# Edge places handed to the scatter in SBUF, and three row norms computed inside the stages that update the rows

## What was changed

Places and index fields stay in SBUF, and the scatter reads them there; a chunk then needs one load and not three. The block of a node comes from a multiplication and a shift, the place from one reduction. Only the last group of each tile and the possible unused groups are padded, not the whole list. Six scatters run in the first stage, 24 in the first norm, 50 in the node tables and 250 in the mixer (before: 0, 18, 46, 266). `RowNorm` does a norm in two halves of five tiles inside the output layer, the combine and the output projection; the output layer loads x in five parts, and the projection turns its input tile by tile.

```diff
                 if scatter is not None:
-                    scatter.begin(pool)
-                    scatter.run(pool, 0, NODES_FROM)
+                    scatter.run(pool, EARLY, NODES_FROM)
...
-NODES_FROM, MIX_FROM = 18, 64
+EARLY, NODES_FROM, MIX_FROM = 6, 30, 80
...
-                sp.wait_ge(done, 1)
-                sp.dma_start(meta.rearrange("(p f) c -> p f c", f=EF), fields[:, :, :]).then_inc(saved, 16)
-                sp.dma_start(slots.rearrange("(p f) -> p f", f=EF), slot[:, :]).then_inc(saved, 16)
-                sp.wait_ge(saved, 32)
...
-                scatter.start(pool)
+                pool.memset(within[:, :], 1.0).then_inc(masked, 1)
+                pool.wait_ge(masked, 1)
+                pool.affine_select(out=within[:, :], in_=within[:, :], compare_op=ALU.is_ge, fill=0.0,
+                                   base=0, pattern=[[-16, 8]], channel_multiplier=1).then_inc(masked, 1)
+                pool.wait_ge(masked, 2)
+                pool.affine_select(out=within[:, :], in_=within[:, :], compare_op=ALU.is_ge, fill=0.0,
+                                   base=15, pattern=[[16, 8]], channel_multiplier=-1).then_inc(masked, 1)
+                scatter.start(pool, pad)
+                pool.wait_ge(listed, 1)
+                scatter.fill(pool, pad, fill_rows)
+                pool.wait_ge(done, 1)
+                scatter.run(pool, 0, EARLY)
...
-                dve.tensor_copy(fields[:, :, 0], d[:, :])
-                dve.tensor_copy(fields[:, :, 1], ids[:, 1, :])
+                link(dve.tensor_scalar(block_i[:, 0, :], d[:, :], 1049.0, None, ALU.mult))
+                link(dve.tensor_single_scalar(block_i[:, 1, :], block_i[:, 0, :], 17, ALU.logical_shift_right))
+                link(dve.tensor_copy(block_n[:, :], block_i[:, 1, :]))
                 for b in range(TILES):
-                    last = dve.tensor_scalar(rank[:, b, :], d[:, :], float(b * P), None, ALU.is_ge)
-                link(last)
-                for b in range(TILES):
-                    last = dve.scalar_tensor_tensor(inside[:, b, :], d[:, :], float((b + 1) * P), rank[:, b, :],
-                                                    ALU.is_lt, ALU.mult)
+                    last = dve.tensor_scalar(inside[:, b, :], block_n[:, :], float(b), None, ALU.is_equal)
...
-                for b in range(TILES):
-                    link(dve.scalar_tensor_tensor(d[:, :], inside[:, b, :], float(-P * b), d[:, :],
-                                                  ALU.mult, ALU.add))
-                link(dve.tensor_copy(fields[:, :, 2], d[:, :]))
+                dve.tensor_copy(fields[:, :, 0], d[:, :])
+                dve.tensor_copy(fields[:, :, 1], ids[:, 1, :])
+                link(dve.scalar_tensor_tensor(fields[:, :, 2], block_n[:, :], -float(P), d[:, :], ALU.mult, ALU.add))
...
+                link(dve.tensor_tensor(picked[:, :], within[:, :], small[:, 1, 0:8], ALU.mult))
+                link(dve.tensor_reduce(fill_f[:, 1:2], picked[:, :], AX.X, ALU.add))
+                link(dve.tensor_tensor(picked[:, 0:2], within[:, 0:2], small[:, 1, 8:10], ALU.mult))
+                link(dve.tensor_reduce(fill_f[:, 2:3], picked[:, 0:2], AX.X, ALU.add))
+                link(dve.tensor_scalar(fill_f[:, 3:5], fill_f[:, 1:3], 1.0, 16.0, ALU.subtract, ALU.mult))
+                link(dve.tensor_scalar(fill_f[:, 1:3], fill_f[:, 3:5], fill_f[:, 0:1], 0.0, ALU.add, ALU.max))
+                dve.tensor_copy(fill_rows[:, :], fill_f[:, 1:3]).then_inc(listed, 1)
...
+                for b in range(TILES):
+                    last = dve.scalar_tensor_tensor(inside[:, b, :], rank[:, b, :], small[0:P, 3, b:b + 1], inside[:, b, :],
+                                                    ALU.add, ALU.mult)
+                link(last)
+                link(dve.tensor_reduce(place[:, :], inside.rearrange("p b f -> p f b"), AX.X, ALU.add))
+                dve.tensor_scalar(slot[:, :], place[:, :], -1.0, None, ALU.add).then_inc(done, 1)
...
-                link(dve.memset(place[:, :], -1.0))
-                for b in range(TILES):
-                    link(dve.scalar_tensor_tensor(term[:, :], rank[:, b, :], small[0:P, 3, b:b + 1], inside[:, b, :],
-                                                  ALU.add, ALU.mult))
-                    link(dve.tensor_tensor(place[:, :], place[:, :], term[:, :], ALU.add))
-                link(dve.tensor_copy(slot[:, :], place[:, :]))
...
+class RowNorm:
...
+    def add_stats(self, dve, t):
+        dve.bn_stats(self.stats[:, t, :], self.x[:, t, :]).then_inc(self.measured, 1)
+    def gather(self, dve, h):
+        part = slice(h * self.HALF, (h + 1) * self.HALF)
+        dve.wait_ge(self.measured, (h + 1) * self.HALF)
+        for t in range(part.start, part.stop):
+            dve.bn_aggr(self.mean_var[:, t, :], self.stats[:, t, :]).then_inc(self.gathered, 1)
+        dve.wait_ge(self.gathered, part.stop)
+        dve.tensor_scalar(self.var[:, part], self.mean_var[:, part, 1], LN_EPS, None, ALU.add).then_inc(self.lifted, 1)
+        dve.wait_ge(self.lifted, h + 1)
+        dve.reciprocal(self.inv_var[:, part], self.var[:, part]).then_inc(self.inverted, 1)
+    def root(self, act, h):
+        part = slice(h * self.HALF, (h + 1) * self.HALF)
+        act.wait_ge(self.inverted, h + 1)
+        act.activation(self.rstd[:, part], self.inv_var[:, part], ACT.Sqrt).then_inc(self.rooted, 1)
+    def scale(self, dve, h):
+        dve.wait_ge(self.rooted, h + 1)
+        for t in range(h * self.HALF, (h + 1) * self.HALF):
+            dve.tensor_scalar(self.xn[:, t, :], self.x[:, t, :], self.mean_var[:, t, 0:1], self.rstd[:, t:t + 1],
+                              ALU.subtract, ALU.mult).then_inc(self.normed, 1)
+    def turn_tile(self, pe, t):
+        pe.wait_ge(self.normed, t + 1)
+        if t >= 2:
+            pe.wait_ge(self.kept, t - 1)
+        for c in range(KD):
+            last = pe.transpose(self.turn[:, t % 2, c * P:(c + 1) * P], self.xn[:, t, c * 128:(c + 1) * 128],
+                                self.k.ident[0:P, 0:P])
+        last.then_inc(self.turned, 1)
+    def keep(self, act, t):
+        act.wait_ge(self.turned, t + 1)
+        act.activation(self.xT[:, :, t * P:(t + 1) * P],
+                       self.turn[:, t % 2, 0:KD * P].rearrange("p (c n) -> p c n", c=KD), ACT.Copy).then_inc(self.kept, 1)
+    def store(self, sp, copies, stored):
+        for t in range(0, TILES, 2):
+            for dram in copies:
+                sp.wait_ge(self.normed, t + 2)
+                for part in PARTS:
+                    sp.dma_start(tiles_of(dram)[part, t:t + 2, :], self.xn[part, t:t + 2, :]).then_inc(stored, 16)
...
 class Ahead:
...
+        self.fields = s.sb("fields", [P, EF, 4])
+        self.slot = s.sb("slot", [P, EF], I32)
...
-    def start(self, pool):
-        pool.memset(self.pad[:, :, :], 0.0).then_inc(self.pad_set, 1)
+        self.pieces = records.rearrange("(p f) c -> p (f c)", f=FILL)
+        self.source = w["edges"].rearrange("(p f) c -> p f c", f=EF)
+    def start(self, pool, pad):
+        self.load(pool, 0)
+        pool.memset(pad[:, :, :], 0.0).then_inc(self.pad_set, 1)
         pool.wait_ge(self.pad_set, 1)
-        pool.memset(self.pad[:, :, 38], -1.0).then_inc(self.pad_set, 1)
+        pool.memset(pad[:, :, 38], -1.0).then_inc(self.pad_set, 1)
         pool.wait_ge(self.pad_set, 2)
-        per = GROUPS * GROUP // 128
-        places = self.records.rearrange("(p f) c -> p f c", f=per)
-        for q in range(per // 36):
-            pool.dma_start(places[:, q * 36:(q + 1) * 36, :], self.pad[:, :, :]).then_inc(self.padded, 16)
-        pool.wait_ge(self.padded, 16 * (per // 36))
...
+        per = GROUP // FILL
+        rows = pad.rearrange("p f c -> p (f c)")
+        for a in range((GROUPS - LAST) * per, GROUPS * per, 128):
+            e = min(a + 128, GROUPS * per)
+            pool.dma_start(self.pieces[a:e, :], rows[0:e - a, :]).then_inc(self.padded, 16)
+        pool.wait_ge(self.padded, 32)
+    def fill(self, pool, pad, fill_rows):
+        for q, count in enumerate((128, (TILES - 8) * 16)):
+            pool.indirect_dma_start(out=self.pieces, out_offset=bass.IndirectOffsetOnAxis(
+                ap=fill_rows[0:count, q:q + 1], axis=0),
+                in_=pad.rearrange("p f c -> p (f c)")[0:count, :], in_offset=None).then_inc(self.padded, 16)
+        pool.wait_ge(self.padded, 64)
...
-        for out_, in_ in zip((self.rec[:, b, :, :], self.met[:, b, :, :], self.plc[:, b, :]), self.sources):
-            pool.dma_start(out_, in_[:, c * ECH:(c + 1) * ECH]).then_inc(self.edges_in[b], 16)
+        pool.dma_start(self.rec[:, b, :, :], self.source[:, c * ECH:(c + 1) * ECH]).then_inc(self.edges_in[b], 16)
...
             if f == 0:
-                pool.wait_ge(self.edges_in[b], 48 * (c // 2 + 1))
-                pool.tensor_copy(self.rec[:, b, :, 36:40], self.met[:, b, :, :]).then_inc(self.merged, 1)
+                pool.wait_ge(self.edges_in[b], 16 * (c // 2 + 1))
```

(178 more changed lines are left out.)

62 lines of the change are left out of this document (18 added, 44 removed).

## The program it belongs to

```python
# x 1250x512; 41250 edges (src, dst), sorted by dst; layernorm without coefficients
edge_index = jnp.stack([src, dst])
xn = _layernorm(x)
x = x + _L0_gnn_ref(xn, edge_attr_4, edge_attr_32, edge_index, ...) + _L0_mix_ref(xn[None], ...)[0]
x = x + _L0_ffn_ref(_layernorm(x)[None], ...)[0]        # 64 experts, top 2, and a shared one
xn = _layernorm(x)
x = x + _L1_gnn_ref(xn, edge_index, ...) + _L1_mix_ref(xn[None], ...)[0]
x = x + _L1_ffn_ref(_layernorm(x)[None], ...)[0]        # switch: 16 experts, top 1
...
# the end of _L0_gnn_ref: messages summed over the edges of a node, then a linear layer
out = jax.ops.segment_sum(edge_feat, edge_dst, num_segments=old_x.shape[0])
out = irrep_linear(out + self_x, W_o0, b_o0, W_o1)
return out + old_x
```

## Baseline

| | |
|---|---|
| three runs | 3261.3, 3268.47, 3272.78 us |
| profiled execution, its span | 3271.91 us, 3270.2 us |
| PE, DVE, ACT, POOL busy | 84%, 58%, 44%, 49% of the span |
| granted TensorE clock, mean | 0.931 of full speed |
| places | 0 to 57 us |
| first norm; node tables; mixer | from 57.0; 99.9; 189.9 us |
| edge stage | from 610.5 to 1930 us |
| output layer of the edges; its norm; routing | from 1930.3; 1965.9; 1999.2 us |
| combine; its norm; convolution | from 2495.7; 2520.5; 2537.5 us |
| turning; output projection; its norm; switch routing | from 3062.6; 3069.9; 3106.3; 3139.5 us |

### Profiler output for the unedited kernel

The page is one execution under the profiler, slowest core; times in us unless marked ns, Lnnn a source line. Parts: engine busy times, 40 slices in busy tenths (PEclk is TensorE's granted clock), DMA queues, the critical chain, the costliest instruction groups (busy, mean ns, idle before and its releaser), DMA issues. The chain is left out here.

```text
span 3270.2 us, 41724 instructions
## 1 busy us (share of the span) xinstructions
PE 2733.9 (84%) x12633; PEld 1458.0 (45%) x12633; DVE 1883.5 (58%) x3055; ACT 1429.0 (44%) x3456; POOL 1617.9 (49%) x1500
## 2 busy tenths in 40 slices
PE   1489997089999999999999977889994999899946
PEld 0343333044444444444444446533331448687633
DVE  6522233188888888888888856634445310555422
ACT  0102221077777777777777841023331102255310
POOL 3768888566777667767667700347771000000023
PEclk9689999599999999999999987999997999999958
DMA  4341112377777777777777714088894100000245
GB/s 159 86 119 33 24 32 54 110 238 241 240 245 244 246 240 240 237 248 245 243 242 240 245 55 149 1 318 326 317 329 147 58 2 1 2 1 0 104 144 178
DMA packets 197721, 521.81 MB, mean 160 GB/s; under 512 B 53885, under 2 KB 72072, under 8 KB 197625
## 3 DMA queue, kind: packets, MB, share of 16 engines
q0 software_dynamic: 118144, 341.47, 32.9%
q1 hardware_dynamic: 79481, 179.11, 15.7%
HBM read 545.02 MB, written 53.60 MB: 183 GB/s over the span
## 5 line engine op out<-in xcount | busy, mean ns | idle before, releaser
L714 POOL DMA_INDIRECT edge_at_d<-table_d,edge_ids x360 | 470.1, 1306 | 166.6 <-issue 92.1
L722 POOL DMA_INDIRECT edge_at_s<-table_s,edge_ids x360 | 373.2, 1037 | 209.2 <-ACT edge_scaled L893 111.4
L578 POOL DMA_INDIRECT records<-records_rec,records_plc x330 | 404.9, 1227 | 104.4 <-issue 101.4
L893 ACT ACTIVATE edge_scaled<-edge_at_s,edge_rec 128x256 f32<-128x256 f32 x1080 | 449.4, 501 | 0.0
L805 PE MATMUL edge_sums<-edge_msg,edge_spread 128*125 128x512 f32 x720 | 386.1, 618 | 15.5 <-DVE edge_msg L1019 6.2
L2428 POOL MEMSET switch_none<- 16x128 f32 x1 | 0.2, 195 | 652.1 <-POOLq L140 652.1
L806 PE MATMUL edge_sums<-edge_scaled,edge_spread 128*125 128x384 f32 x720 | 293.0, 489 | 0.0
L742 PE MATMUL edge_turn<-k_ident,edge_at_s 128*128 128x128 f32 x1080 | 139.4, 280 | 120.4 <-DVE edge_at_s L964 119.5
L987 DVE TENSOR_TENSOR edge_ww<-edge_wb,edge_wa_sb 128x1024 f32<-128x1024 f32 x180 | 219.8, 1221 | 25.4 <-ACT edge_wa_sb L880 18.9
L806 PEld LDWEIGHTS edge_sums<-edge_scaled,edge_spread 128*125 128x125 f32 x720 | 136.2, 189 | 175.6 <-issue 175.6
L964 DVE TENSOR_TENSOR edge_at_s<-edge_at_s,edge_at_d 128x1536 f32<-128x1536 f32 x90 | 158.4, 1760 | 94.8 <-DMA edge_at_s<-table_s,edge_ids 94.4
(11 more groups left out here) (392 smaller groups left out, 5482.8 us busy)
## 6 DMA issues: line engine op xcount, KB each, us to landing
experts_mat<-in_L_ffn_w_dram SPq DMA_DIRECT2D x54, 1024.0 KB, 8.2
ffn_mat<-in_L_ffn_w_dram SPq DMA_DIRECT2D x42, 1024.0 KB, 8.3
sw_switch<-in_L_ffn_expert_w_dram SPq DMA_DIRECT2D x16, 1024.0 KB, 11.1
records<-records_pad POOLq DMA_DIRECT2D x10, 720.0 KB, 16.8
edge_rec<-records SPq DMA_DIRECT2D x90, 80.0 KB
records_rec<-in_edges_dram POOLq DMA_DIRECT2D x10, 644.5 KB
edge_at_d<-table_d,edge_ids POOLq DMA_INDIRECT x360
edge_at_s<-table_s,edge_ids POOLq DMA_INDIRECT x360
```

The source lines that it names most:

```text
L578: pool.indirect_dma_start(out=self.records, out_offset=bass.IndirectOffsetOnAxis(ap=self.plc[:, b, f:f + 1], axis=0), in_=self.rec[:, b, f ...
L714: pool.indirect_dma_start(out=at_d[:, rd, j, :], out_offset=None, in_=table_d, in_offset=bass.IndirectOffsetOnAxis(ap=ids[:, rr, j, 0:1], ...
L722: pool.indirect_dma_start(out=at_s[:, rs, j, :], out_offset=None, in_=table_s, in_offset=bass.IndirectOffsetOnAxis(ap=ids[:, rr, j, 1:2], ...
L893: done = act.activation(scaled[:, c % 2, j, m, :, :], units[:, 1 + m:5:3 - m, :], ACT.Copy, scale=rec[:, c % RINGR, j, 33 + m:34 + m])
```

## On the chip

Faster: a run takes 2.3% less time than it did.

The changed kernel took 3193.21 us, the median of four executions (3185.9 to 3196.26); the kernel before took 3270.62 us beside it (3261.3 to 3272.78). The ratio is 0.9765, with a 95% interval of 0.9739 to 0.9792: 77 us, or 2.3%, faster. The profiled execution of after took 3185.9 us, the shortest of its four, with a span of 3184.1 us and a mean granted clock of 0.941 (before 3270.2 us and 0.931). So the two traces lie 86 us apart, 9 more than the medians.

A forecast was written before the change was run, and what follows sets the result against it. Up to the edge stage the kernel was taken as bound by GpSimd's serial scatters. Savings of 42 + 22 + 5 + 15 = 84 us gave 3184 us, range 3160 to 3215.

The forecast's parts named there:

- edge stage starts earlier: Start to the edge stage: first scatter 29 us earlier, fewer loads on GpSimd's queue 11 us; about 42 us earlier in all.
- output layer and its norm: Edges' output stage, 1930 to 1999 us: x loaded by pairs of tiles ends VectorE's 14.0 us idle; 22 of 69 us saved.
- combine and its norm: Combine with its norm, 42 us long: forecast to lose about 5 us.
- turn, projection and norm: From 3062.6 to 3139.5 us: merged, each tile's turn joins the projection and half the norm hides; 15 us saved.
- The bound, GpSimd's chain of scatters: Up to the edge stage: 330 scatters run one after another on GpSimd, 63.90 to 605.6 us, and set its start.
- Trip through DRAM and loads, 42 us: Before the edge stage: no DRAM trip, VectorE chain 9 us shorter, first scatter at about 35 us; two loads fewer per chunk.
- The mixer's start, forecast at 178: Mixer ahead of the edge stage: start moves from 190 to about 178 us, end near 548, before the scatter at 563.
- The slower side, every scatter at 1.65 us: Scatter chain: reading places in place slows all 330 scatters, 158 us lost against 84 saved, 3342 us; chance of slower 0.02.

## Afterwards

### Why the prediction was right

It forecast 3184 us, 84 us less, with a range of 3160 to 3215; the time was 3193.21 us, 77 less. The main cause is two gains that add up and hardly touch each other. With the edge places kept on chip alone the kernel took 3229.45 us against 3265.39 before, 36 us; with the three norms merged and x in five loads alone it took 3233.22 us, 32 us. The product of the two ratios, 0.9887 x 0.9911 = 0.9799, is 0.3% above after's 0.9765, no more than the noise of the two.

| term of the forecast | forecast, us | between the traces, us |
|---|---|---|
| edge stage starts earlier | 42 | 37.1 |
| output layer and its norm | 22 | 18.0 |
| combine and its norm | 5 | 5.0 |
| turn, projection and norm | 15 | 16.7 |
| routing to the combine | not named | 5.0 |

- **The bound, GpSimd's chain of scatters.** Right. The edge stage opens 6 us behind the last scatter's start before and after (604.41 to 610.5, 567.33 to 573.38), so what the chain gains the kernel gains; the mixer's x stores end at 555 and never set the start.
- **Trip through DRAM and loads, 42 us.** Right mechanism, a little too large. The first scatter moved by 27.2 us (63.90 to 36.69) where 29 was forecast, and the chain itself shortened by 9.9 us (540.5 to 530.6) where 11 was forecast: of the twenty loads that go, the first chunk's two lie ahead of the first scatter; the other eighteen took 0.59 us each, 10.6 us, and the nine copies of the fields became 0.8 us longer. The two forecast terms make 40, and 42 was written. With the slots and fields sent through DRAM again, and all else as in after, the edge stage started at 602.2: the trip and its loads are 28.8 us of the 37.1. The VectorE chain has its slots ready 8.3 us sooner (43.66 to 35.38), close to the 9 us estimated for it. That the two make up 37.1 us is partly chance: in the kernel with the trip the first scatter came 11.5 us sooner than before's, and its scatters took 3.2 us longer.
- **The mixer's start, forecast at 178.** It came at 184.6, 5 us earlier than before and not 12. GpSimd gave its share of scatters at 172.7 us and then sat idle 11.9 us until the stage ahead had ended. The forecast took the chain as closed, which the trace before had not shown either: 14.5 us of idle time stood at the same place. It cost nothing in the sum, since the mixer was not the bound.
- **Output layer, 22 us.** The mechanism was right, the size 4 us too large. The first addition came 4.4 us into the stage, as forecast (about 4); with x in one load it came after 15.1 us and the stretch to the routing took 64.1 us instead of 51.2. Five loads in the old output layer, with the norm still a stage of its own, shortened the stretch by 10.4 us. So the loads are 10.4 to 12.9 us, where the forecast's 14.0 less 4 makes 10. What was mis-sized is the other 12 us that the forecast leaves for the merged norm: on top of the five loads it brought 7.3 us (58.5 to 51.2). Behind the last half's scaling (1926.2 us) TensorE still had the last tiles' turns and routing logits to do, and took until 1940 at a granted clock of 0.57: 14 us that stand bare. The halves do not end VectorE's work sooner (29.7 us into the stage, 29.2 with the norm whole); they let TensorE turn and score the first tiles earlier, for with the norm whole these 14.3 us were 19.6, and the stretch took 56.0.
- **Combine 5 us, projection 15 us.** Right: 5.0 and 16.7. With whole norms in the merged stages the projection's stretch took 68.7 us instead of 60.2, so its 16.7 us are half merging the turn and norm into the stage (8.2), half the halves (8.5). Over all three stages the halves are worth 14.8 us of the trace, and that kernel took 3209.08 us. Part of the 16.7 is luck: with the same merged stages, but the places sent through DRAM, the projection's stretch took 63.8 us in two kernels, since its first 6 us had a granted clock of 0.72 and not 1.00 and the clock fell earlier in its tail. There it is 13.1 us less than before.
- **The slower side, every scatter at 1.65 us.** It did not happen: one scatter's mean is 1225 ns, 1227 before; the 1.65 us ones stand where the mixer's tail runs, in both kernels.
- **What was missed.** The routing to the combine became 5.0 us shorter, which no part of the change touches. With both five loads and merged norm it took 490.5 to 491.6 us, with only one of the two 494.4, with neither 496.1 and 496.5. The traces put most of the 5.0 us on TensorE's clock (rows below). The stage starts at a granted clock of 0.50 before and of 1.00 in after, and VectorE reaches the last product of the shared expert's first block 8.7 us into it before and 6.8 in after: 1.9 us. Some 66 us into the stage the same 32 matmuls take 10.00 us before, with the clock down to 0.52, and 7.01 us in after, at 1.00: 3.0 us. The start alone decides little: with the places sent through DRAM the stage started at 0.63, had no such dip, and took 490.5 us, the least of all. Why the clock dips in some kernels and not in others is not shown.

The sum came near because misses of opposite sign nearly cancelled: 9 us too much in two terms, 7 too little in the projection and the routing. The remaining 9 us between traces (86) and medians (77) is the run-to-run spread, and 3.8 of it lies in an edge stage that the change does not alter.

### What to carry to other kernels

Where one engine's issue chain ends last, count everything that keeps its first instruction from going (here a trip through DRAM, 15.7 us to the first scatter) and every further issue on its queue (0.59 us a load, 10.6 us in all); and look for idle gaps inside the chain, for 11.9 us still stand here ahead of the mixer. For a stage that waits on one big load, split the load by the consumer's first tiles: it was worth 10.4 to 12.9 us of a 69 us stretch. A norm by halves did not end VectorE's work sooner here; it let TensorE begin with the first tiles, which left 14.3 us of its work behind the last scaling and not 19.6. Size that tail by the turns and matmuls behind the last half, at the clock that the trace grants there.

### What the runs showed of the hardware

TensorE was busy all the time in some stretches here and had half its clock. The windows of after (stretch, us, busy us and instructions of PE, PEld, DVE, ACT, POOL, then the granted clock, DMA share, GB/s), at the output layer's tail, the routing's start and the projection's tail:

```profile
1924.00:1940.00 16.00, 15.54 (x84) 15.53 (x84) 2.23 (x5) 3.25 (x6) 0.00 (x0) 0.57 0.30 96
...
1940.00:1944.00 4.00, 3.68 (x19) 3.23 (x18) 3.42 (x24) 1.28 (x1) 0.99 (x3) 1.00 0.57 198
...
3034.00:3038.00 4.00, 3.07 (x26) 2.69 (x24) 2.96 (x11) 0.91 (x3) 0.00 (x0) 1.00 0.00 0
...
3041.00:3052.00 11.00, 11.00 (x56) 11.00 (x55) 0.00 (x0) 2.36 (x4) 0.00 (x0) 0.50 0.75 234
```

The same of before, the last 16 us of the edges' norm and the routing's start:

```profile
1983.00:1999.00 16.00, 15.92 (x79) 15.73 (x77) 0.00 (x0) 3.53 (x6) 0.00 (x0) 0.50 0.10 31
...
1999.00:2003.00 4.00, 3.76 (x9) 3.14 (x10) 3.61 (x26) 1.28 (x1) 0.99 (x3) 0.50 0.61 211
```

From 3041 to 3052 the matmul records of turns and 16-column logits fill all of 11.00 us and the granted clock is 0.50 of full speed (1.2 GHz), where just before, behind the long projection matmuls, it was 1.00 (2.4 GHz) with 3.07 of 4.00 us busy. Sixteen logits take 1.82 us at the full clock (3039.01) and 3.38 at half (3041.36). The routing after the output layer starts at 1.00 in after and at 0.50 in before; its busy time ahead of that does not tell the two apart, for TensorE was busy for 15.54 of 16.00 us in after and for 15.92 of 16.00 in before. What raised the clock in after, some 2 us before the stage's end (sixteen logits in 1.99 us from 1938.14, 3.47 from 1929.22), is not shown.

The dip in the routing, before (first two rows: the matmuls, and the window they lie in) and after:

```profile
2065.78 10.00 PE L1559 MATMUL route_pair<-late_xT,sharing_hidden 128*128 128x250 f32 x32 [3.32 <-DVE route_hT L1619]
...
2068.00:2072.00 4.00, 4.00 (x11) 3.26 (x10) 0.55 (x2) 0.00 (x0) 3.09 (x4) 0.52 0.06 1
...
2005.09 7.01 PE L1741 MATMUL route_pair<-late_xT,sharing_hidden 128*128 128x250 f32 x32 [3.33 <-DVE route_hT L1801]
...
2008.00:2012.00 4.00, 4.00 (x20) 3.33 (x18) 2.72 (x4) 0.38 (x1) 3.09 (x3) 1.00 0.09 1
```

Both times TensorE had been idle for 3.3 us, waiting for VectorE.

One scatter in each kernel is far longer than the rest, soon after the chain starts. In after:

```profile
61.65 5.68 POOL L674 DMA_INDIRECT records<-records_rec,records_slot  x1 [0.30 <-issue]
```

It was 5.09 us long in before and 6.50 us in the kernel with the norms and loads alone. Its cause stays open.
